# A table scan by matmul, cut into 7 slices of 14 rows on 128 partitions, with 68 of 448 lookups scanned

## The chip, the cores and the metric

The kernel runs on one core of one Trainium2 chip. The metric is the device time of one execution in microseconds (us). A core has five engines that run side by side, each in its own order: TensorE (PE in the profile; its weight loads are PEld), VectorE (DVE), ScalarE (ACT), GpSimd (POOL) and SyncE (SP). They wait for each other through semaphores. TensorE's clock has two levels, 1.2 and 2.4 GHz; the profile shows which one was granted.

## The reference

28 embedding rows of 64 numbers are looked up for each of 2048 samples: one of a user table, one of an item table (125,000 rows each), 26 of sparse tables of 12,500 rows. They are put side by side (1792 numbers) and go through a small network.

```python
ue = user_emb[user_ids]
ie = item_emb[item_ids]
se = jax.vmap(lambda t, idx: t[idx], in_axes=(0, 1), out_axes=1)(sparse_tables, sparse_features)
se = se.reshape(se.shape[0], -1)
concat = jnp.concatenate([ue, ie, se], axis=-1)
h = jax.nn.relu(concat @ W1 + b1)          # hidden = 128
raw = h @ W2 + b2
return jax.nn.sigmoid(raw)
```

## The kernel before

The 2048 samples are 16 tiles of 128; the 28 looked-up columns are 14 chunks of two. A lookup of one column for one tile (448 in all) is made in one of two ways.

**Gather.** 388 lookups are indirect DMAs that GpSimd issues, one after another (L207), into the buffers `x0` to `x3`, a ring over the chunks.

**Scan.** 60 lookups (tables 25, 24 and 23 for all 16 tiles, table 22 for 12; the list `SCANS`) are made with matmuls against a whole table. The table is loaded by SyncE (L198) with 100 rows to a partition on 125 partitions, in 10 slices of 10 rows (640 numbers). ScalarE rounds each slice to `high` (L349), VectorE takes the rest, `low` (L248). TensorE spreads the wanted row numbers of a tile over the partitions (`spread_ps`, L391), VectorE compares them with the partition's own numbers and makes 10 masks of 125x128 (L256), and TensorE multiplies each mask with the `high` and the `low` slice, in two halves of 320 columns for two banks `pick_ps0` and `pick_ps1` (L405): 10 x 2 x 2 = 40 matmuls a scan. VectorE multiplies each half with a one-hot row (`select`, L268, into `picked`) and adds up 10 candidates (`add_up`, L277).

**Jobs.** What is looked up is turned by TensorE, four tiles of a chunk at once (`turn`, L428, into `xt_ps`), copied by ScalarE (`move`, L357) and multiplied with W1 (`multiply`, L436, into one of four banks `h_ps0` to `h_ps3`, one for each quad of tiles). There are 59 such jobs; the last quad that is gathered is cut into four single tiles. A planner at the top of the function (constants `SCAN_US`, `GROUP_US`, `GATHER_US`, `LEAD_US`) decides behind which scan each job goes, at most two behind one scan; the rest, six jobs, follows when all scans are done. At the end come ReLU (L362), 32 matmuls with one column for the second layer (L465) and the sigmoid.

**Waits that matter.** Scan n+1 may start when both halves of scan n were read by `select` (`picked_read`). A new table's `high` slice k may be written when the last scan of the old table has used slice k (`slice_used`), and VectorE makes nine of ten `low` slices of the new table ahead of the last `select` of the old one. A table's first scan waits slice by slice for `low_ready`.

Of the kernel before, what the change touches and what calls it, by code (L numbers as in the profile page):

```python
# [13 lines left out]
P = 128  # L14
# [6 lines left out]
MASKS = 3  # L21


SCANS = [(25, 16), (24, 16), (23, 16), (22, 12)]

REST_BEFORE = 5

REACH = 10
MAGIC = 12582912.0

SCAN_US, GROUP_US, GATHER_US, LEAD_US = 6.2, 1.8, 1.25, 14.0
# [7 lines left out]
def rec_mlp(nc, user_ids, item_ids, sparse_ids, user_emb, item_emb, sparse_tables, W1, b1, W2, b2,  # L39
# [29 lines left out]
    rest = [(f, t) for f, count in SCANS for t in range(count, tiles)]  # L69


    ready = []
    for c in range(gathered_chunks):
        for q in range(quads):
            at = LEAD_US + GATHER_US * (per_chunk * TOGETHER * (c * quads + q + 1) + len(rest) * (c >= REST_BEFORE))
            if (c, q) == (gathered_chunks - 1, quads - 1):
                ready += [(at, 0, (c, q * TOGETHER + t, 1)) for t in range(TOGETHER)]
            else:
                ready.append((at, 0, (c, q * TOGETHER, TOGETHER)))
    for c in range(gathered_chunks, chunks):  # L80
        for q in range(quads):
            tile = range(q * TOGETHER, (q + 1) * TOGETHER)
            need = [scan_at[f, t] for f in (per_chunk * c - 2, per_chunk * c - 1) for t in tile if (f, t) in scan_at]
            ready.append((0.0, max(need) + 1, (c, q * TOGETHER, TOGETHER)))
    jobs, after = [], [[] for _ in scan]
    now = LEAD_US
    for n in range(len(scan)):
        now += SCAN_US
        for _ in range(2):
            may = [r for r in ready if r[0] <= now and r[1] <= n]  # L90
            if may:
                ready.remove(may[0])
                jobs.append(may[0][2])
                after[n].append(len(jobs) - 1)
                now += GROUP_US
    ready.sort(key=lambda r: (r[0] > 0, r[0], r[1]))
# [4 lines left out]
    opens = [min(job_at[c, t] for c in range(chunks) for t in range(q * TOGETHER, (q + 1) * TOGETHER)) for q in range(quads)]  # L101
    closes = [max(job_at[c, t] for c in range(chunks) for t in range(q * TOGETHER, (q + 1) * TOGETHER)) for q in range(quads)]
    close_order = sorted(range(quads), key=lambda q: closes[q])
    assert all(jobs[j][2] == TOGETHER for j in opens)

    with ExitStack() as ctx:
# [14 lines left out]
        field_rows = sb("field_rows", [P, tiles, fields], U32)  # L121
        wanted = sb("wanted", [P, tiles, len(SCANS)])
# [7 lines left out]
        held = sb("held", [P, slices])  # L130
# [8 lines left out]
        x_scan = [sb(f"x_scan{c}", [P, tiles, P]) for c in range(scanned_chunks)]  # L139
        xt = [sb(f"xt{k}", [P, TOGETHER * P]) for k in range(2)]  # L140
        table = sb("table", [holders, slices, cols])
        high = sb("high", [holders, slices, cols], F32R)
        low = sb("low", [holders, slices, cols], F32R)
        mask = [sb(f"mask{m}", [holders, slices, P], F32R) for m in range(MASKS)]
# [39 lines left out]
        def x_of(c):  # L184
            return x[c % RING] if c < gathered_chunks else x_scan[c - gathered_chunks]
# [319 lines left out]
```

## Time and profile before

| what | us |
|---|---|
| median of 3 runs | 511.17 (510.27 to 511.81) |
| the profiled execution | 511.8 |
| its span, first to last instruction | 510.0 |
| TensorE busy in it | 454.1 |
| GpSimd busy in it | 373.0 |
| VectorE busy in it | 248.7 |
| ScalarE busy in it | 63.5 |

The mean granted clock of TensorE was 0.976 of full speed. The span is what the rows below divide; 1.8 us of the execution's time lie outside it. Matmuls are pipelined, so a busy time of one includes the time in which the next already runs; distances between starts tell the pace. Times are from the span's start.

### The profile page before, as it was taken

The numbers are of one execution on the slowest core, as the hardware profiler recorded it, in microseconds if no ns is written. First come the engines' busy times: TensorE is split into PE (matmuls) and PEld (weight loads), VectorE is DVE, ScalarE is ACT, GpSimd is POOL, SyncE is SP. The second block draws the span as 40 slices with busy tenths as digits, with TensorE's granted clock in tenths as the row PEclk, the third lists the DMA queues.
The fourth block names the chain that finished last, engine by engine and source line by source line (L and its number), as shares of the span: only waits on it lengthen the run. The fifth ranks groups of instructions, "written<-read, shape, count | busy, mean of one in ns | idle before, by whom it ended". The sixth has DMA issues, their size and how long they took to land.

```text
span 510.0 us, 6924 instructions
## 1 busy us (share of the span) xinstructions
PE 454.1 (89%) x2834; PEld 417.4 (82%) x2834; DVE 248.7 (49%) x298; ACT 63.5 (12%) x106; POOL 373.0 (73%) x392
## 2 busy tenths in 40 slices
PE   0069999999979999999898999999999899998986
PEld 0059899899969988988797889898989788897975
DVE  4445445544494544535529454445547645255130
ACT  0320000000050001000005000000004110000022
POOL 5777777777777777777777777777777777777750
PEclk9987999999998999999999999999999899999998
DMA  7545533333244534422234542233343433333330
GB/s 157 138 144 147 130 28 28 26 28 26 28 62 147 120 26 29 27 28 27 27 28 68 148 114 26 28 28 26 27 29 25 27 26 28 27 28 27 27 25 1
DMA packets 20751, 27.20 MB, mean 53 GB/s; under 512 B 7464, under 2 KB 9512, under 8 KB 20720
## 3 DMA queue, kind: packets, MB, share of 16 engines
q0 software_dynamic: 12416, 12.74, 30.6%
q1 hardware_dynamic: 5488, 12.82, 6.6%
q10 hardware_dynamic: 2816, 1.21, 1.1%
q8 instruction: 22, 0.36, 0.3%
q14 instruction: 9, 0.07, 0.0%
HBM read 26.73 MB, written 0.01 MB: 52 GB/s over the span
## 4 chain that ended last, share of the span: by engine, by line
PE 86%; SPq 4%; issue 3%; DMA 3%; DVE 2%; ACT 2%
PE pick_ps L405 70%; PE h_ps L436 11%; PE xt_ps L428 5%; SPq L198 4%; DMA table<-L_rec_sparse_tables_dram 3%; DVE picked L268 2%; ACT xt L357 1%; PE spread_ps L465 1%; PE spread_ps L391 1%; DVE low L248 0%; ACT high L349 0%; SPq L191 0%; ACT y L381 0%
## 5 line engine op out<-in xcount | busy, mean ns | idle before, releaser
L207 POOL DMA_INDIRECT x<-L_rec_sparse_tables_dram,field_rows x352 | 336.1, 955 | 107.3 <-issue 106.7
L405 PE MATMUL pick_ps<-high,mask 125*128 125x320 f32 x1200 | 365.0, 319 | 25.8 <-DVE picked L268 9.5
L405 PE MATMUL pick_ps<-low,mask 125*128 125x320 f32 x1200 | 359.2, 314 | 0.0
L405 PEld LDWEIGHTS pick_ps<-high,mask 125*128 125x128 f32 x1200 | 230.7, 192 | 29.7 <-issue 24.3
L405 PEld LDWEIGHTS pick_ps<-low,mask 125*128 125x128 f32 x1200 | 231.1, 193 | 0.0
L268 DVE TENSOR_TENSOR picked<-pick_ps,one_hot 128x320 f32<-128x320 f32 x120 | 53.4, 486 | 222.9 <-PE pick_ps L405 222.8
L256 DVE TENSOR_TENSOR mask<-spread_ps,held 125x1280 fp32r<-125x1280 f32 x60 | 88.9, 1481 | 0.0
L357 ACT COPY xt<-xt_ps 128x512 f32<-128x512 f32 (+1 forms) x59 | 33.3, 564 | 412.2 <-PE xt_ps L428 412.1
L277 DVE TENSOR_REDUCE x_scan<-picked 128x64 f32<-128x640 f32 x60 | 77.2, 1287 | 2.0
L436 PE MATMUL h_ps<-xt,w 128*128 128x512 f32 (+1 forms) x118 | 61.4, 602 | 8.2 <-ACT xt L357 8.2
L428 PEld LDWEIGHTS xt_ps<-eye,x 128*128 128x128 f32 x192 | 23.9, 141 | 24.5 <-issue 24.5
L248 DVE TENSOR_TENSOR low<-table,high 125x640 fp32r<-125x640 f32 x40 | 30.6, 819 | 13.4 <-ACT high L349 13.4
L391 PE MATMUL spread_ps<-eye_r,reach_of 128*125 128x128 f32 x60 | 14.3, 238 | 19.8 <-DVE eye_r L299 10.9
L428 PE MATMUL xt_ps<-eye,x 128*128 128x128 f32 x192 | 29.3, 273 | 0.0
L391 PEld LDWEIGHTS spread_ps<-eye_r,reach_of 128*125 128x125 f32 x60 | 11.6, 193 | 20.1 <-DVE eye_r L299 10.9
L349 ACT CAST high<-table 125x640 fp32r<-125x640 f32 x40 | 26.2, 723 | 13.5 <-DMA table<-L_rec_sparse_tables_dram 13.4
L436 PEld LDWEIGHTS h_ps<-xt,w 128*128 128x128 f32 x118 | 18.0, 191 | 11.8 <-ACT xt L357 11.8
L207 POOL DMA_INDIRECT x<-in_L_rec_user_emb_dram,pair_rows x16 | 15.8, 987 | 7.6 <-issue 4.6
L207 POOL DMA_INDIRECT x<-in_L_rec_item_emb_dram,pair_rows x16 | 17.1, 1066 | 4.9 <-issue 4.9
L428 PEld LDWEIGHTS xt_ps<-eye,x_scan 128*128 128x128 f32 x32 | 4.0, 141 | 4.2 <-issue 4.2
L428 PE MATMUL xt_ps<-eye,x_scan 128*128 128x128 f32 x32 | 4.8, 273 | 0.0
L207 POOL DMA_INDIRECT x_scan<-L_rec_sparse_tables_dram,field_rows x4 | 3.8, 945 | 1.2 <-issue 1.2
(25 smaller groups left out, 18.7 us busy)
## 6 DMA issues: line engine op xcount, KB each, us to landing
table<-L_rec_sparse_tables_dram SPq DMA_DIRECT2D x40, 312.5 KB
x<-L_rec_sparse_tables_dram,field_rows POOLq DMA_INDIRECT x352, 3.4
w<-in_L_rec_W_dram ACTq DMA_DIRECT2D x1, 896.0 KB, 22.5
x<-in_L_rec_user_emb_dram,pair_rows POOLq DMA_INDIRECT x16, 4.2
x<-in_L_rec_item_emb_dram,pair_rows POOLq DMA_INDIRECT x16, 4.3
field_ids<-n_r_sparse_features_dram ACTq DMA_DIRECT2D x1, 208.0 KB, 5.1
eye<-eye_dram ACTq DMA_DIRECT2D x1, 64.0 KB, 3.6
x_scan<-L_rec_sparse_tables_dram,field_rows POOLq DMA_INDIRECT x4, 3.8
```

Source lines behind the costliest of these rows:

```text
L198: sp.dma_start(table[:, k, :], rows[:, k * cols:(k + 1) * cols]).then_inc(table_loaded[k], DMA_INC)
L207: nc.gpsimd.indirect_dma_start(out=to, out_offset=None, in_=source, in_offset=bass.IndirectOffsetOnAxis(ap=rows, axis=0), element_offset=o ...
L248: nc.vector.tensor_tensor(low[:, k, :], table[:, k, :], high[:, k, :], ALU.subtract).then_inc(low_ready, 1)
L256: nc.vector.tensor_tensor(mask[m % MASKS][:], spread_ps[:holders, :P].unsqueeze(1).broadcast_to([holders, slices, P]), held[:holders, :].u ...
L268: nc.vector.tensor_tensor(picked[n % 2][:, s, :], pick_ps[k][:, :half].rearrange("p (s e) -> p s e", e=emb), one_hot[:, t, a, s].unsqueeze ...
L277: nc.vector.tensor_reduce(x_of((f + 2) // per_chunk)[:, t, at:at + emb], picked[n % 2][:].rearrange("p s e -> p e s"), AXIS.X, ALU.add).th ...
L349: nc.scalar.copy(high[:, k, :], table[:, k, :]).then_inc(high_ready, 1)
L357: nc.scalar.copy(xt[j % 2][:, :size], xt_ps[:, :size]).then_inc(moved, 1)
L391: nc.tensor.matmul(spread_ps[:holders, :P], reach_of[:, t, a:a + 1].broadcast_to([P, holders]), eye_r[:], start=True, stop=True).then_inc( ...
L405: mm = nc.tensor.matmul(pick_ps[b][:, :half], mask[n % MASKS][:, k, :], part[:, k, b * half:(b + 1) * half], start=(k == 0 and part is hig ...
L428: mm = nc.tensor.transpose(xt_ps[:, t * P:(t + 1) * P], x_of(c)[:, first + t, :], eye[:])
L436: nc.tensor.matmul(h_ps[q][:, at:at + count * P], w1[:, c, :], xt[j % 2][:, :count * P], start=(j == opens[q]), stop=(job_at_end(j, q))).t ...
```

## The change

The tables lie on 128 partitions with 98 rows to a partition (the last one holds 54), in 7 slices of 14 rows, so a slice is 896 numbers and a half is 448 columns. A scan is 7 x 2 x 2 = 28 matmuls of 448 columns. The list `SCANS` has table 22 for all 16 tiles and table 21 for 4: 68 scans, 380 gathers. `picked` is laid out with the 14 candidates innermost, so `select` writes with a step of 14 numbers and `add_up` reads without a step. The loads of a slice are cut by partitions into 112 and 16 (15 for the slices that the last partition lacks; a short one of its own for the slice that it holds in part), and GpSimd first clears what the last partition doesn't hold. W1 and the small weights are loaded by SyncE behind the first table. The first three tiles are scanned together, slice by slice, with `h_ps0` to `h_ps3` as the banks of the second and third. From then on a scan's first matmul into a bank waits for that bank's `select` alone, and at most one job goes behind a scan. Three of the four second-layer pieces move in between the last jobs.

```diff
-SCANS = [(25, 16), (24, 16), (23, 16), (22, 12)]
+SCANS = [(25, 16), (24, 16), (23, 16), (22, 16), (21, 4)]
-REACH = 10
+REACH = 14
+SLICES = 7
+SPREAD = 112
-SCAN_US, GROUP_US, GATHER_US, LEAD_US = 6.2, 1.8, 1.25, 14.0
+SCAN_US, GROUP_US, GATHER_US, LEAD_US = 5.8, 1.4, 1.25, 13.0
...
-        picked = [sb(f"picked{k}", [P, REACH, emb]) for k in range(2)]
+        picked = [sb(f"picked{k}", [P, emb, REACH]) for k in range(2)]
...
+        def load_parts(k):
+            rows = min(REACH, in_last - k * REACH)
+            if rows == REACH:
+                return [(0, SPREAD, REACH), (SPREAD, P, REACH)]
+            return [(0, SPREAD, REACH), (SPREAD, P - 1, REACH)] + [(P - 1, P, rows)] * (rows > 0)
+        def banks_of(n):
+            return pick_ps if n == 0 or n >= FIRST else h_ps[2 * n - 2:2 * n]
...
-                    sp.dma_start(table[:, k, :], rows[:, k * cols:(k + 1) * cols]).then_inc(table_loaded[k], DMA_INC)
+                    for first, end, rows in load_parts(k):
+                        sp.dma_start(table[first:end, k, :rows * emb], table_rows(f, first, end, k, rows)).then_inc(table_loaded[k], DMA_INC)
...
+            nc.gpsimd.memset(table[P - 32:, :, :].rearrange("p k c -> p (k c)")[:, in_last * emb:], 0.0).then_inc(tail_clear, 1)
...
+            def scan_slice(n, k):
+                for b in range(2):
+                    if k == 0 and n >= FIRST:
+                        pe.wait_ge(picked_read, (2 * (n - 1) if n > FIRST else 0) + b + 1)
+                    for part in (high, low):
+                        mm = nc.tensor.matmul(banks_of(n)[b][:, :half], mask[n % MASKS][:, k, :], part[:, k, b * half:(b + 1) * half],
+                                              start=(k == 0 and part is high), stop=(k == SLICES - 1 and part is low))
+            def scan_first():
+                for k in range(SLICES):
+                    pe.wait_ge(low_ready, k + 1)
+                    for n in range(FIRST):
+                        if k == 0:
+                            pe.wait_ge(mask_ready, n + 1)
+                        scan_slice(n, k)
...
             for j in left:
                 multiply(j - 1)
                 turn(j)
+                for q in close_order[:-1]:
+                    if relu_behind[q] == j - 1:
+                        head(q)
```

TensorE at its start, before: three spreads of row numbers, and then one scan with mask 0.

```order
L391 MATMUL spread_ps<-eye_r,reach_of 125x128 x3
L405 MATMUL pick_ps0<-high,mask0 128x320
L405 MATMUL pick_ps0<-low,mask0 128x320
L405 MATMUL pick_ps1<-high,mask0 128x320
L405 MATMUL pick_ps1<-low,mask0 128x320
```

The same place in the changed kernel: four spreads, then slice 0 for three scans with masks 0, 1 and 2.

```order
L436 MATMUL spread_ps<-eye_r,reach_of 128x128 x4
L446 MATMUL pick_ps0<-high,mask0 128x448
L446 MATMUL pick_ps0<-low,mask0 128x448
L446 MATMUL pick_ps1<-high,mask0 128x448
L446 MATMUL pick_ps1<-low,mask0 128x448
L446 MATMUL h_ps0<-high,mask1 128x448
L446 MATMUL h_ps0<-low,mask1 128x448
L446 MATMUL h_ps1<-high,mask1 128x448
L446 MATMUL h_ps1<-low,mask1 128x448
L446 MATMUL h_ps2<-high,mask2 128x448
L446 MATMUL h_ps2<-low,mask2 128x448
```

Scans 1 and 2 moved into the time of scan 0, at 12 matmuls a slice in place of 4.

VectorE at its start, before: masks and `low` slices in turn, behind `one_hot`.

```order
L305 TENSOR_TENSOR one_hot<-within,numbers 128x640
L256 TENSOR_TENSOR mask<-spread_ps,held 125x1280
L248 TENSOR_TENSOR low<-table,high 125x640 x3
L256 TENSOR_TENSOR mask<-spread_ps,held 125x1280
L248 TENSOR_TENSOR low<-table,high 125x640 x3
L256 TENSOR_TENSOR mask<-spread_ps,held 125x1280
L248 TENSOR_TENSOR low<-table,high 125x640 x4
```

The same place in the changed kernel.

```order
L287 TENSOR_TENSOR low<-table,high 128x896
L296 TENSOR_TENSOR mask<-spread_ps,held 128x896 x3
L287 TENSOR_TENSOR low<-table,high 128x896
L296 TENSOR_TENSOR mask<-spread_ps,held 128x896
L287 TENSOR_TENSOR low<-table,high 128x896 x5
L348 SCALAR_TENSOR_TENSOR within<-reach_f,wanted 128x80
L352 TENSOR_TENSOR one_hot<-within,numbers 128x1120
```

Three masks stand behind the first `low` slice, and `one_hot` moved behind all of them.

TensorE behind its last scan, before: six jobs are left, and all 32 matmuls of the second layer (the x16 row stands for two instructions each) come last.

```order
L436 MATMUL h_ps2<-xt0,w1 128x512
L428 MATMUL xt_ps<-eye,x3 128x128
L436 MATMUL h_ps3<-xt1,w1 128x128
L428 MATMUL xt_ps<-eye,x3 128x128
L436 MATMUL h_ps3<-xt0,w1 128x128
L428 MATMUL xt_ps<-eye,x3 128x128
L436 MATMUL h_ps3<-xt1,w1 128x128
L428 MATMUL xt_ps<-eye,x3 128x128
L436 MATMUL h_ps3<-xt0,w1 128x128
L465 MATMUL spread_ps<-w2_col,relu_h 128x1 x16
```

The same place in the changed kernel, where five jobs are left.

```order
L496 MATMUL h_ps0<-xt0,w1 128x512
L485 MATMUL xt_ps<-eye,x_kept0 128x128
L521 MATMUL spread_ps<-w2_col,relu_h 128x1 x8
L496 MATMUL h_ps3<-xt1,w1 128x128
L485 MATMUL xt_ps<-eye,x_kept0 128x128
L521 MATMUL spread_ps<-w2_col,relu_h 128x1 x4
L496 MATMUL h_ps3<-xt0,w1 128x128
L485 MATMUL xt_ps<-eye,x_kept0 128x128
L496 MATMUL h_ps3<-xt1,w1 128x128
L485 MATMUL xt_ps<-eye,x_kept0 128x128
L496 MATMUL h_ps3<-xt0,w1 128x128
L521 MATMUL spread_ps<-w2_col,relu_h 128x1 x4
```

Three quarters of the second layer moved up between the single tiles.

## Rows read from the trace of the kernel before

**Rows 1.** The page, part 1: busy us (share of the span) xinstructions.

```profile
PE 454.1 (89%) x2834; PEld 417.4 (82%) x2834; DVE 248.7 (49%) x298; ACT 63.5 (12%) x106; POOL 373.0 (73%) x392
```

**Rows 2.** Chain that ended last, 120 to 200 us: start, us, what.

```profile
128.27 5.87 PE pick_ps L405 x40
...
135.55 5.87 PE pick_ps L405 x40
...
148.76 3.53 issue
152.29 8.70 PE pick_ps L405 x40
...
176.95 5.59 PE pick_ps L405 x38
...
183.59 6.11 PE pick_ps L405 x40
...
193.35 5.87 PE pick_ps L405 x40
```

**Rows 3.** The same chain at the two later changes of table.

```profile
277.13 2.18 issue
...
398.87 7.62 PE pick_ps L405 x40
```

**Rows 4.** The same chain, where the fourth scan (scan 3) begins.

```profile
56.65 5.59 PE pick_ps L405 x38
```

**Rows 5.** Timeline of TensorE: start, us, instruction; half clock, then full clock.

```profile
25.87 0.47 PE L405 MATMUL pick_ps<-high,mask 125*128 125x320 f32 x1
...
28.00 0.47 PE L405 MATMUL pick_ps<-high,mask 125*128 125x320 f32 x1
...
239.75 0.31 PE L405 MATMUL pick_ps<-low,mask 125*128 125x320 f32 x1
...
244.44 0.31 PE L405 MATMUL pick_ps<-low,mask 125*128 125x320 f32 x1
...
484.95 1.02 PE L436 MATMUL h_ps<-xt,w 128*128 128x512 f32 x2
...
485.81 0.60 PE L428 MATMUL xt_ps<-eye,x 128*128 128x128 f32 x4
```

**Rows 6.** Timeline at the start: first spread, and `high` slices 8 and 9.

```profile
10.91 0.47 PE L391 MATMUL spread_ps<-eye_r,reach_of 128*125 128x128 f32 x1 [10.91 <-DVE eye_r L299]
...
33.31 0.72 ACT L349 CAST high<-table 125x640 fp32r<-125x640 f32 x1 [1.93 <-DMA table<-L_rec_sparse_tables_dram]
...
35.89 0.72 ACT L349 CAST high<-table 125x640 fp32r<-125x640 f32 x1 [1.86 <-DMA table<-L_rec_sparse_tables_dram]
```

**Rows 7.** DMA queues, part 3: packets, MB, share of 16 engines' span.

```profile
q1 hardware_dynamic: 5488, 12.82, 6.6%
```

**Rows 8.** Groups by line and form: count | busy us, mean ns | idle before, releasers.

```profile
L256 DVE TENSOR_TENSOR mask<-spread_ps,held 125x1280 fp32r<-125x1280 f32 x60 | 88.9, 1481 | 0.0
L277 DVE TENSOR_REDUCE x_scan<-picked 128x64 f32<-128x640 f32 x60 | 77.2, 1287 | 2.0
...
L268 DVE TENSOR_TENSOR picked<-pick_ps,one_hot 128x320 f32<-128x320 f32 x120 | 53.4, 486 | 222.9 <-PE pick_ps L405 222.8
...
L248 DVE TENSOR_TENSOR low<-table,high 125x640 fp32r<-125x640 f32 x40 | 30.6, 819 | 13.4 <-ACT high L349 13.4
```

**Rows 9.** GpSimd's gathers as a group; landing (issues: KB, median us); the last one.

```profile
L207 POOL DMA_INDIRECT x<-L_rec_sparse_tables_dram,field_rows x352 | 336.1, 955 | 107.3 <-issue 106.7 <-PE xt_ps L428 0.6
...
x<-L_rec_sparse_tables_dram,field_rows POOLq DMA_INDIRECT x352, 3.4
...
493.25 0.95 POOL L207 DMA_INDIRECT x<-L_rec_sparse_tables_dram,field_rows  x1 [0.30 <-issue]
```

**Rows 10.** Timeline at the end: last single tile turned, second layer.

```profile
502.54 0.27 PE L428 MATMUL xt_ps<-eye,x 128*128 128x128 f32 x1
...
503.49 4.34 PE L465 MATMUL spread_ps<-w_col,relu_h 128*128 128x1 f32 x32
```

More of the change, by code:

```diff
@@ L68, in rec_mlp, with fields_of, scans_for, gathers_for @@
     last_of_table = {n for n, (a, t) in enumerate(scan) if t == SCANS[a][1] - 1}
[L69 to L84, printed above, removed]
+    def fields_of(c):
+        return [per_chunk * c - 2 + n for n in range(per_chunk)]
+    def scans_for(c, first, count):
+        return [scan_at[f, t] for f in fields_of(c) for t in range(first, first + count) if (f, t) in scan_at]
+    def gathers_for(c, first, count):
+        return [(f, t) for t in range(first, first + count) for f in fields_of(c) if (f, t) not in scan_at]
+    parts = [(c, q * TOGETHER, TOGETHER) for c in range(chunks) for q in range(quads)]
+    final = max(n for n, part in enumerate(parts) if gathers_for(*part))
+    parts[final:final + 1] = [(parts[final][0], parts[final][1] + t, 1) for t in range(TOGETHER)]
+    ready, count = [], 0
+    for part in parts:
+        count += len(gathers_for(*part))
+        ready.append((LEAD_US + GATHER_US * count if gathers_for(*part) else 0.0, max(scans_for(*part), default=-1) + 1, part))
     jobs, after = [], [[] for _ in scan]
@@ L88, in rec_mlp @@
         now += SCAN_US
[L89 to L96, printed above, removed]
+        may = [r for r in ready if r[0] <= now and r[1] <= n and n >= FIRST - 1]
+        if may:
+            ready.remove(may[0])
+            after[n].append(len(jobs))
+            jobs.append(may[0][2])
+            now += GROUP_US
+    ready.sort(key=lambda r: (r[0], r[1]))
     left = range(len(jobs), len(jobs) + len(ready))
@@ L138, in rec_mlp @@
         x = [sb(f"x{r}", [P, tiles, P]) for r in range(RING)]
-        x_scan = [sb(f"x_scan{c}", [P, tiles, P]) for c in range(scanned_chunks)]
+        x_kept = [sb(f"x_kept{c}", [P, tiles, P]) for c in range(kept)]
         xt = [sb(f"xt{k}", [P, TOGETHER * P]) for k in range(2)]
[L141 to L144, printed above, removed]
-        picked = [sb(f"picked{k}", [P, REACH, emb]) for k in range(2)]
+        table = sb("table", [P, SLICES, cols])
+        high = sb("high", [P, SLICES, cols], F32R)
+        low = sb("low", [P, SLICES, cols], F32R)
+        mask = [sb(f"mask{m}", [P, SLICES, P], F32R) for m in range(MASKS)]
+        picked = [sb(f"picked{k}", [P, emb, REACH]) for k in range(2)]
         relu_h = sb("relu_h", [P, B])
@@ L158, in rec_mlp @@
         head_loaded = sem("head_loaded")
[L159 removed]
+        tail_clear = sem("tail_clear")
+        table_loaded = [sem(f"table_loaded_{k}") for k in range(SLICES)]
         pair_rows_ready = sem("pair_rows_ready")
@@ L316, in _ @@
                 if split:
-                    for k in range(slices - 1):
+                    for k in range(SLICES - 1):
                         low_part(scan[n][0] + 1, k)
@@ L368, in _ @@
                 if n in last_of_table and n + 1 < len(scan):
-                    for k in range(slices):
+                    for k in range(SLICES):
                         high_part(scan[n][0] + 1, k)
@@ L454, in _, with head @@
                     turn(j)
+            def head(q):
+                pe.wait_ge(relu_ready, close_order.index(q) + 1)
+                pe.wait_ge(mask_ready, len(scan))
+                for t in range(q * TOGETHER, (q + 1) * TOGETHER):
+                    mm = nc.tensor.matmul(spread_ps[:, t:t + 1], relu_h[:, t * P:(t + 1) * P], w2_col[:], start=True, stop=True)
+                if q == close_order[-1]:
+                    mm.then_inc(raw_ready, 1)
             for j in left:
```

243 lines of the change are left out of this document (125 added, 118 removed).

## The prediction

> **What bounds the kernel now.** I read the page's busy times first, then the chain of work that ended last, then timelines where the chain shows something. TensorE is busy 454.1 us of 510.0, VectorE for half of it [rows 1], and the chain is TensorE nearly throughout. It has a beat: a scan of 40 matmuls takes 5.87 us, and with one job behind it (two matmuls of 512 columns, four turns, the spread of the next rows) the next scan starts 7.28 us after this one (128.27 and 135.55 [rows 2]), so a job and its surroundings cost 1.41. Without a job the next scan still starts 6.65 us after (176.95 to 183.59, where the 38 matmuls and the 6.11 show the wait for `select`), so such a scan has 0.79 of stall. A second job behind one scan costs 2.24: from 183.59 to 193.35 are 9.76 us, 0.24 of them belonging to that later count, less 7.28. The reader is to see second how near GpSimd is: its last gather starts at 493.25 and lands some 3.4 later [rows 9], while the turn of the last single tile is at 502.54 [rows 10]. TensorE ends last, with some 6 us of room on the other side. A gain on TensorE counts until GpSimd is met.
>
> **1. Columns of a scan.** Before, 32 starts from 239.75 to 244.44 give 146.5 ns a matmul of 320 columns at 2.4 GHz [rows 5]; 320 columns need 133.3, so 13.2 are over. At 1.2 GHz eight starts from 25.87 to 28.00 give 266 ns, which is 320 / 1.2 with nothing over. The two f32 matmuls of 512 columns, each twice through, take 0.86 us from 484.95 to 485.81, where 2048 / 2.4 is 0.853: 3 ns over each. What the 13 ns are isn't shown, and 448 columns aren't in the trace. The floor is 448 / 2.4 = 187, the top is 146.5 x 1.4 = 205, and 13 ns added to each matmul gives 200. Two rows of three show no excess that grows with columns or passes; a stream that is long against what stands between two matmuls hides it. I take 190 (187 and the f32 row's 3), so 28 x 0.190 = 5.32 us a scan, and keep 187 and 205 as ends. From scan 3 on there were 57 scans, 57 x 5.86 = 334.0; now 65 x 5.32 = 345.8: **+11.8**.
>
> The Trainium skill (TensorE: Matmul & The Clock Gate, "Wait — 56ns, not 53.3ns?") gives a matmul at full clock N / 2.4 plus a fixed 2.5 ns, at half clock nothing more. The half-clock row agrees, the full-clock row of 320 columns doesn't (146.5 against 135.8). By the page a scan would be 28 x 189.2 = 5.30 us, an estimate; by the row's excess kept whole, 5.60.
>
> **2. Start.** Scan 3 began at 56.65 [rows 4]. The slices then came 2.6 us apart (33.31, 35.89 [rows 6]), 320 kB each, 123 GB/s. The loads' queue moved 12.82 MB in 6.6% of 16 x 510 engine-us, 23.8 GB/s an engine [rows 7]: the loads ran as on five engines. Parts of 112 and 16 partitions go evenly on 16; I take three times the rate or more, so the 3.2 MB are there by 14 us and VectorE paces instead. The first spread stood at 10.91 [rows 6]; it stays about there, since it waits for the same constants. VectorE then makes a `low` slice (819 ns x 1.4 = 1.15), three masks (1.48 x 0.7 = 1.04 each) [rows 8]; the first mask is there at 13.6. TensorE takes 12 matmuls a slice: the first 12 at half clock 4.5 us, then 6 x 12 x 0.190 = 13.7, above VectorE's 1.15 a slice. With 0.7 for the first job's turn, scan 3 starts at 32.5: **-24.1**. If the loads go no faster, slice 6 comes at 36 as before and scan 3 starts at 40.5 (-16).
>
> The Trainium skill (DMA: Bandwidth & Descriptors, "Why a DMA increments its semaphore by 16 and not by 1") says that a transfer uses the largest number of engines up to 16 that divides its outer sizes: 5 for 125 partitions, 16 for 112. The queue's row agrees with the 5.
>
> **3. Jobs.** By the planner's lists, 44 first jobs and 7 second ones stood behind scans from scan 3 on, 44 x 1.41 + 7 x 2.24 = 77.7; now 53, all first, 74.7: **-3.0**. Scans without job that aren't at a change of table: 12 x 0.79 = 9.5 before, 10 now. `select` grows from 486 to some 620 ns [rows 8], but only its first half is waited for: stall some 0.6, 6.0: **-3.5**.
>
> **4. Changes of table.** Three before: stalls 3.53 [rows 2], 2.18 [rows 3] and another like it, 7.9 in all; half-clock time behind them 8.70 - 5.87 and 7.62 - 5.87, 4.6. Now four, two with a job ahead. Ahead of `select` stand six `low` slices of 1.15 in place of nine of 0.82: 6.9 against 7.4, so the stall stays about 2.4 with a job and 3.7 without, 12.2; half clock behind the two long ones 2.8 each, behind the others 1 each, 7.6. In all 19.8 - 12.5: **+7.3**. Queued behind the waiting `select` on VectorE are the last `low` slice, `add_up` and the next mask; TensorE needs that mask only a scan later.
>
> **5. End.** One quad fewer is left (2.24). Of the 32 matmuls with one column (4.34 us [rows 10]) 24 move in between the single tiles, where TensorE waits for ScalarE's copies only 0.3 to 0.6 at a time, so little is hidden, some 0.2: **-2.4**.
>
> **6. GpSimd.** Its pitch is (336.1 + 107.3) / 352 = 1.26 us a gather [rows 9]. Eight fewer: -10.1; the clearing of the last partition's rest and both id loads on one queue: +0.5. The last gather starts at 483.7 and lands at 487.1. From the turn of the last tile to the end were 7.5 us, less the moved 24 x 0.136 = 3.3: 4.2. GpSimd alone would end the span at 491.3. Clearing lies beside the wait for ids; SyncE's slices 3 to 6 wait for it, at the most 2 us and under cover of slices 0 to 2.
>
> **Sum.** 510.0 + 11.8 - 24.1 - 3.0 - 3.5 + 7.3 - 2.4 = 496.1 of span, above GpSimd's 491.3. With 1.8 outside it, and the profiled execution 0.6 above the median: **497 us**. Its own range is 491 (GpSimd's end, 187 ns) to 504.
>
> **Rivals.**
>
> A, slower: **the 13 ns are paid by every matmul of 448 columns too.** 65 x 28 + 84 = 1904 matmuls turn each ns into 1.9 us. At 200 ns a scan is 5.60, less than 5.86, but eight more are made: 497 + 19 = 516, a little less where stalls shrink, 515; at 205, 525. It decides from 197.5 ns on, where the sum reaches 511. For it: the full-clock row is the only one of this kind of matmul at this clock, and weight loads follow each other faster elsewhere (32 in 4.34 us, 136 ns [rows 10], one column each), so the pair isn't bound by them alone. Against it: the two rows without excess.
>
> B: **`select` slows since it writes with a step.** `add_up` read with a step of 64 numbers and took 1287 ns for 640, 2.0 ns each, where `select` took 486 for 320 [rows 8]. If the step costs as much in a write, `select` takes 0.95 instead of 0.62; 10 stalls and 4 changes grow by 0.7 each, and behind a job the second bank's `select` ends as late as TensorE comes to it (some 0.05 x 53): 12 in all, **509**; with A, 525 and over. `add_up`'s gain from it lies on VectorE, which waits anyway.
>
> The Trainium skill (SBUF — State Buffer, "Door 1: The DMA port swizzle") says that accesses which leave a 16-byte line each time pay a penalty. `add_up`'s row agrees for reads; no row here shows a write.
>
> C: **the split loads go no faster** (bound by memory, or gathers in the way): start -16 and not -24, **505**.
>
> **Chances.** Forecast 0.43, A 0.27, B 0.14, C 0.08, others 0.08. The range holds 8 in 10 from 491 to 520: left out are A's upper part, B with A, and a few in 100 below. A measurement of this kernel can tell 0.3% from no change, so 509.6 and 512.7 are the bounds of same. Faster: forecast 0.42, C 0.07, half of B, a little of A and others, 0.62. Same: 0.09. Slower: most of A, a part of B, others, 0.29.
>
> **What would show it.** Step 1: distance of two starts of 448 columns, 190 or 200. Step 2: the seventh `high` slice written by 18 us, scan 3 at 32 to 34. Steps 3 and 4: a beat of 6.7 us with a job, 5.9 without, stalls of 2 to 4 us at four changes of table. `select` near 620 ns, `add_up` near or under 1.3 us. Step 6: last gather at 484; if TensorE's single tiles then wait for gathers, the kernel is at GpSimd's bound. The prediction is wrong if the pace is above 195, or if TensorE waits for `select` behind a job.

## The result, and the profile after

| | us |
|---|---|
| kernel before, median of 4 runs beside it | 510.72 (509.63 to 511.81) |
| changed kernel, median of 4 runs | 522.78 (521.18 to 524.34) |
| ratio, 95% interval | 1.0236 (1.0191 to 1.0281) |
| span of the profiled execution | 522.6 |

The forecast was 497.0 with a range of 491 to 520; the kernel came out above the range. Run once more beside the kernel before, it gave 521.72 with a ratio of 1.0201 (1.0152 to 1.025; experiment e8 below). It is slower, by about 2%. In all the experiments' runs the kernel before took 509.5 to 515.2 us, at a mean granted clock of 0.983 in the shortest and 0.970 in the longest, so a difference of 2 or 3 us between two experiments decides nothing by itself.

The page, busy times, the loads' queue and the clock in 40 slices (they answer to [rows 1, 7]):

```profile
PE 490.0 (94%) x2346; PEld 420.5 (80%) x2346; DVE 296.3 (57%) x322; ACT 68.3 (13%) x102; POOL 372.8 (71%) x385
q1 hardware_dynamic: 8242, 16.95, 12.7%
PEclk9999999998999999998999999997999999998997
```

TensorE is busy 36 us longer than before, in a span 12.6 us longer, so it waits less. The queue moved 16.95 MB in 12.7% of 16 engines' span, some 16 GB/s an engine where it was 23.8. ScalarE gets the seven slices of 459 kB 1.8 us apart (7.00 to 17.68, below), some 257 GB/s, which is what 16 engines at 16 GB/s would move; this is an estimate.

VectorE's groups by line and form, as in [rows 8]: count, busy us, mean ns, idle before.

```profile
L308 DVE TENSOR_TENSOR picked<-pick_ps,one_hot 128x448 f32<-128x448 f32 x132 | 112.4, 926 | 205.0 <-PE pick_ps L446 205.0
L316 DVE TENSOR_REDUCE x_kept<-picked 128x64 f32<-128x896 f32 x68 | 73.8, 1085 | 2.2
L296 DVE TENSOR_TENSOR mask<-spread_ps,held 128x896 fp32r<-128x896 f32 x68 | 73.3, 1080 | 0.0
L287 DVE TENSOR_TENSOR low<-table,high 128x896 fp32r<-128x896 f32 x35 | 36.1, 1084 | 1.4 <-ACT high L391 1.4
```

`select` (L308) takes 926 ns; the forecast had 620. `add_up` (L316) dropped from 1287 to 1085 ns, though it adds 896 numbers and not 640. Masks (L296) and `low` slices (L287) are within 0.07 us of the forecast's 1.04 and 1.15.

The chain that ended last, 120 to 200 us (start, us, what), beside [rows 2]:

```profile
125.61 7.10 PE pick_ps L446 x26
...
140.21 0.93 DVE picked L308
...
141.18 5.63 PE pick_ps L446 x26
...
148.22 5.68 PE pick_ps L446 x28
...
155.30 5.68 PE pick_ps L446 x28
```

A scan takes 5.67 to 5.68 us in place of the 5.32 forecast, and with a job the next starts 7.08 after (148.22 to 155.30): the job's 1.41 is as it was. At 140.21 TensorE waits for a `select` where no job lies between. The 26 matmuls from 125.61, at 7.10 us, follow a change of table, in part at half clock.

TensorE's timeline tells the pace of 448 columns, the start and the end; single rows, with the idle time ahead in brackets:

```profile
29.67 0.45 PE L446 MATMUL pick_ps<-high,mask 128*128 128x448 f32 x1
...
140.50 0.44 PE L446 MATMUL pick_ps<-high,mask 128*128 128x448 f32 x1 [0.64 <-DVE picked L308]
...
148.26 0.36 PE L446 MATMUL pick_ps<-low,mask 128*128 128x448 f32 x1
...
150.69 0.36 PE L446 MATMUL pick_ps<-low,mask 128*128 128x448 f32 x1
...
242.31 0.63 PE L446 MATMUL pick_ps<-high,mask 128*128 128x448 f32 x1 [3.35 <-DVE picked L308]
...
506.20 1.02 PE L496 MATMUL h_ps<-xt,w 128*128 128x512 f32 x2
...
518.50 1.87 PE L521 MATMUL spread_ps<-w_col,relu_h 128*128 128x1 f32 x8 [0.84 <-ACT relu_h L404]
```

From 148.26 to 150.69 are 12 starts: **202.5 ns** a matmul at 2.4 GHz. Scan 3 starts at 29.67. At 242.31, a change of table, the scan waited 3.35 us for `select`. Behind the last scan (506.20) come 16.4 us of jobs, second layer and store. GpSimd and ScalarE, same view:

```profile
7.00 0.94 ACT L391 CAST high<-table 128x896 fp32r<-128x896 f32 x1
...
17.68 0.95 ACT L391 CAST high<-table 128x896 fp32r<-128x896 f32 x1 [1.20 <-DMA table<-L_rec_sparse_tables_dram]
...
489.14 0.95 POOL L251 DMA_INDIRECT x_kept<-L_rec_sparse_tables_dram,field_rows  x1 [0.30 <-issue]
```

The seventh `high` slice is written at 17.68 (18 forecast). The last gather is issued at 489.14 (483.7 forecast), 29 us before TensorE's last row: GpSimd does not bound this kernel.

**The account**, forecast 496.1 of span, measured 522.6:

| term | forecast | measured | miss |
|---|---|---|---|
| 65 scans | 65 x 5.32 = 345.8 | 65 x 5.67 = 368.6 | +22.8 |
| 10 scans without job, stall | 6.0 | 10 x 1.26 = 12.6 | +6.6 |
| first scans: scan 4 follows scan 3 after 8.15, not 7.08 | 0 | 1.1 | +1.1 |
| changes of table | 19.8 | 4.5 + 5.3 + 6.4 + 3.9 = 20.1 | +0.3 |
| 53 jobs | 74.7 | 74.7 | 0 |
| scan 3 starts | 32.5 | 29.67 | -2.8 |
| end, and what the terms leave over | | | -1.5 |

Together +26.5. The 1.26 is (6.62 + 7.39 - 7.08 - 5.67): the scan without job is followed after 6.62, and the scan behind it, late for its second bank, after 7.39. The first matmuls of three scans, the first without a job behind it:

```profile
87.49 0.45 PE L446 MATMUL pick_ps<-high,mask 128*128 128x448 f32 x1
...
94.11 0.44 PE L446 MATMUL pick_ps<-high,mask 128*128 128x448 f32 x1 [0.64 <-DVE picked L308]
...
101.50 0.45 PE L446 MATMUL pick_ps<-high,mask 128*128 128x448 f32 x1
```

The four changes of table are not the same in every execution: in e8, the same kernel, they cost 17.4 us and not 20.1 (the first scan of the fifth table was followed after 7.40 us there, and after 8.80 here), which is most of the difference between the two spans, 519.2 and 522.6.

### The profile page after: what moved, and what is told of

It is laid out like the page before. It is cut to its first block, busy times and chain, and to the rows that moved or that the text cites. A ratio compares the mean times of both kernels' runs of the same rounds, so it can differ in the third digit from the quotient of the medians.

```text
span 522.6 us, 6035 instructions
## 1 busy us (share of the span) xinstructions
PE 490.0 (94%) x2346; PEld 420.5 (80%) x2346; DVE 296.3 (57%) x322; ACT 68.3 (13%) x102; POOL 372.8 (71%) x385
## 3 DMA queue, kind: packets, MB, share of 16 engines
q1 hardware_dynamic: 8242, 16.95, 12.7%
HBM read 29.67 MB, written 0.01 MB: 57 GB/s over the span
## 4 chain that ended last, share of the span: by engine, by line
PE 84%; DVE 10%; issue 3%; DMA 1%; ACT 1%; SPq 0%; DVEq 0%; ACTq 0%
PE pick_ps L446 68%; PE h_ps L496 9%; DVE picked L308 4%; DVE low L287 4%; PE xt_ps L485 4%; PE h_ps L446 2%; DVE mask L296 1%; DMA table<-L_rec_sparse_tables_dram 1%; PE spread_ps L521 1%; PE spread_ps L436 1%; ACT xt L399 0%; ACT high L391 0%; ACT relu_h L404 0%; SPq L237 0%; SPq L228 0%
## 5 line engine op out<-in xcount | busy, mean ns | idle before, releaser
L446 PE MATMUL pick_ps<-high,mask 128*128 128x448 f32 x924 | 349.7, 378 | 20.1 <-DVE picked L308 17.6
L446 PE MATMUL pick_ps<-low,mask 128*128 128x448 f32 x924 | 342.5, 371 | 0.0
L308 DVE TENSOR_TENSOR picked<-pick_ps,one_hot 128x448 f32<-128x448 f32 x132 | 112.4, 926 | 205.0 <-PE pick_ps L446 205.0
L446 PEld LDWEIGHTS pick_ps<-high,mask 128*128 128x128 f32 x924 | 176.9, 191 | 42.5 <-issue 23.0
L446 PEld LDWEIGHTS pick_ps<-low,mask 128*128 128x128 f32 x924 | 177.1, 192 | 13.3
L316 DVE TENSOR_REDUCE x_kept<-picked 128x64 f32<-128x896 f32 x68 | 73.8, 1085 | 2.2
L296 DVE TENSOR_TENSOR mask<-spread_ps,held 128x896 fp32r<-128x896 f32 x68 | 73.3, 1080 | 0.0
L287 DVE TENSOR_TENSOR low<-table,high 128x896 fp32r<-128x896 f32 x35 | 36.1, 1084 | 1.4 <-ACT high L391 1.4
L251 POOL DMA_INDIRECT x_kept<-L_rec_sparse_tables_dram,field_rows x28 | 28.5, 1019 | 8.5 <-issue 8.5
L391 ACT CAST high<-table 128x896 fp32r<-128x896 f32 x35 | 30.6, 938 | 13.1 <-PE pick_ps L446 8.0
L251 POOL DMA_INDIRECT x<-in_L_rec_user_emb_dram,pair_rows x16 | 16.4, 1022 | 5.8 <-issue 4.6
## 6 DMA issues: line engine op xcount, KB each, us to landing
w<-in_L_rec_W_dram SPq DMA_DIRECT2D x1, 896.0 KB, 12.7
```

The lines of the kernel that those rows point to most:

```text
L251: nc.gpsimd.indirect_dma_start(out=to, out_offset=None, in_=source, in_offset=bass.IndirectOffsetOnAxis(ap=rows, axis=0), element_offset=o ...
L287: nc.vector.tensor_tensor(low[:, k, :], table[:, k, :], high[:, k, :], ALU.subtract).then_inc(low_ready, 1)
L296: nc.vector.tensor_tensor(mask[m % MASKS][:], spread_ps[:, at:at + P].unsqueeze(1).broadcast_to([P, SLICES, P]), held[:].unsqueeze(2).broa ...
L308: nc.vector.tensor_tensor(picked[n % 2][:, :, s].rearrange("p e s -> p s e"), banks_of(n)[k][:, :half].rearrange("p (s e) -> p s e", e=emb ...
L316: nc.vector.tensor_reduce(place(SCANS[a][0], t), picked[n % 2][:], AXIS.X, ALU.add).then_inc(selected, 1)
L391: nc.scalar.copy(high[:, k, :], table[:, k, :]).then_inc(high_ready, 1)
```

## The experiments

All ratios are to the kernel before on the same chip, by medians, with a 95% interval. Theory 1: the 448-column pace (rival A) carries the miss, and `select`'s step (rival B) comes on top. Against it stood that loads, jobs or table changes cost more than forecast.

**e1: `picked` laid out as before**, the rest as changed.

```diff
-        picked = [sb(f"picked{k}", [P, emb, REACH]) for k in range(2)]
+        picked = [sb(f"picked{k}", [P, REACH, emb]) for k in range(2)]
...
-                nc.vector.tensor_tensor(picked[n % 2][:, :, s].rearrange("p e s -> p s e"),
+                nc.vector.tensor_tensor(picked[n % 2][:, s, :],
```

> The changed kernel with the layout of picked as before the change: select writes without a step, add_up reads with a step of 64 numbers. Theory (the write's step is what makes select 926 ns): select falls to 620 (486 ns x 448/320 less the fixed part), add_up rises to 1.8 us (1287 x 1.4), the stall of a scan without job falls from 1.26 to 0.7 us (10 of them), each of four changes of table gains 0.6, the time falls by 6 to 10 us to 513 to 517. Rival (the longer select is paid by something else, such as the PSUM read, and not by the step): select stays above 850 ns, the time stays at 523 or rises.

518.02 us, 1.0132 (1.0074 to 1.0191), a microsecond above what was expected.

```profile
L308 DVE TENSOR_TENSOR picked<-pick_ps,one_hot 128x448 f32<-128x448 f32 x132 | 76.2, 619 | 185.3 <-PE pick_ps L446 185.3
L316 DVE TENSOR_REDUCE x_kept<-picked 128x64 f32<-128x896 f32 x68 | 119.3, 1755 | 2.2
```

`select` falls to the 619 ns forecast, `add_up` rises to 1755, and the scan without job is followed after 6.32, then 7.14: a stall of 0.71 in place of 1.26. The ten stalls alone make that 5.5 us, and the medians differ by 4 to 5, though the interval touches that of e8. So the step in the write costs some 5 us of the whole, less than the forecast's 12 for rival B: behind a job, TensorE never waited for the second `select` (7.08 in both kernels). The kernel stays slower than the one before, so this is not the main cause.

**e2 and e3: 64 and 60 scans.** Only the list differs.

```diff
-SCANS = [(25, 16), (24, 16), (23, 16), (22, 16), (21, 4)]
+SCANS = [(25, 16), (24, 16), (23, 16), (22, 16)]
```

(e3: `(22, 12)` as the last.)

> The changed kernel without the four lookups in table 21: 64 scans, 384 gathers, three changes of table. Theory (TensorE's matmuls are the bound, 202.5 ns a matmul of 448 columns): 4 x 28 x 0.2025 = 22.7 us and one change of table (4 us) less on TensorE, 496; GpSimd's last gather 5 us later, which ends the span near 496 too: 495 to 500. Rival (GpSimd's gathers bound the changed kernel, the eight added scans pay for themselves): no faster than 522.

> The changed kernel with the 60 scans of the kernel before (tables 25, 24, 23 for 16 tiles and 22 for 12), 388 gathers. Theory: TensorE would be done by 473, so the gathers bound: 388 x 1.26 us, landing and the last tile's chain, 500 to 505; the single tiles then wait for gathers. That would put the optimum of the number of scans at 64. Rival (something else than the number of scans and the pace holds the changed kernel, such as the clock or the start): above 508.

e2: 504.79 us, 0.9855 (0.9799 to 0.9911). e3: 513.33 us, 1.003 (1.0004 to 1.0056). TensorE's timeline of e2, then of e3:

```profile
486.81 1.12 PE L485 MATMUL xt_ps<-eye,x 128*128 128x128 f32 x4 [4.29 <-DMA x<-L_rec_sparse_tables_dram,field_rows]
```

```profile
464.90 1.11 PE L485 MATMUL xt_ps<-eye,x 128*128 128x128 f32 x4 [7.51 <-DMA x<-L_rec_sparse_tables_dram,field_rows]
...
494.87 1.11 PE L485 MATMUL xt_ps<-eye,x 128*128 128x128 f32 x4 [5.49 <-DMA x<-L_rec_sparse_tables_dram,field_rows]
```

e2 came 5 to 10 us above its expectation and e3 8 to 13, beyond the 508 that stood for its rival. The trace still shows what the theory said: in e3 TensorE waits four times for gathers, 25.2 us in all, and its clock falls to 1.2 GHz. What both expectations had too low was the end: from the start of the last gather (496.44 in e3, 493.42 in e2) to the end of the span are 14.3 and 10.4 us. With 60 scans GpSimd ends the kernel, with 68 TensorE does.

**e4 and e9: the paces by themselves.** Streams of 40 matmuls and little else; neither computes a lookup or the network.

```python
for width in WIDTHS:
    for i in range(EACH):
        mm = nc.tensor.matmul(banks[i % 2][:, :width], eye_r[:], wide[:, :width], start=(i < 2), stop=(i >= EACH - 2))
```

> Not the computation: no lookup and no network is computed. TensorE makes 40 f32r matmuls in a row, each with its own weight load, for 448, 128, 256, 320, 384, 448 and 512 columns, then 20 f32 matmuls of 256 and of 512 columns; then VectorE multiplies 448 numbers from PSUM into SBUF with a write step of 1, 2, 4, 8, 14 and 16 numbers, the same from SBUF with these steps in the read, and adds up 64 x 14 numbers without and with a step of 64. Theory 1 (a fixed excess for each matmul, 13 ns, over columns / 2.4): 200 ns at 448, 226.5 at 512. Theory 2 (excess in proportion, 10%): 205 at 448, 235 at 512. Theory 3 (a floor of 146 ns for the pair of weight load and matmul): 190 at 448, 146 at 256. Write step: 14 costs 0.3 us more than 1 if select's 926 ns are the step's; from which step on it costs is open.

> A kernel of nothing but measured streams (it computes no lookup and no network): 40 float32r matmuls each of 416, 432, 440, 448, 456, 464 and 480 columns, then 448 into a single bank, 448 from an operand that begins 64 columns later, 40 bf16 matmuls each of 256, 448 and 512 columns, 20 float32 ones of 448. In the runs so far 448 columns took 202 to 206 ns, where 13.3 ns over columns / 2.4 would be 200. Theory 1, the 13.3 ns belong to the float32r matmul and nothing else counts: 186.6, 193.3, 196.6, 200, 203.3, 206.6, 213.3 ns; 448 the same into one bank and from the shifted operand. Theory 2, something falls due at 448 columns alone: 448 stands 2 to 6 ns above the line of its neighbours, and the shifted operand tells whether it goes with the width or the address. bf16: 16 over (as float32r does) if the excess belongs to a weight load ahead of each matmul, 2.5 to 3 over (as float32 does) if it belongs to float32r.

Some groups by form of e4 (L69 float32r), then of e9 (L71 and L75 float32r, the latter from the shifted operand, L78 bf16). Busy time over the count is the pace, plus some 0.16 us in all for the last one's drain.

```profile
L69 PE MATMUL bank<-wide,eye_r 128*128 128x512 f32 x40 | 9.3, 390 | 0.0
L69 PE MATMUL bank<-wide,eye_r 128*128 128x384 f32 x40 | 7.1, 334 | 0.0
```

```profile
L71 PE MATMUL bank<-wide,eye_r 128*128 128x448 f32 x40 | 8.3, 365 | 0.0
L75 PE MATMUL bank<-wide,eye_r 128*128 128x448 f32 x40 | 8.3, 365 | 0.0
L71 PE MATMUL bank<-wide,eye_r 128*128 128x432 f32 x40 | 8.0, 358 | 0.0
L78 PE MATMUL bank<-wide_b,eye_b 128*128 128x448 bf16 x40 | 7.7, 352 | 0.0
```

From start to start at full clock, float32r took 120, 146.5, 173.4 and 226.7 ns for 256, 320, 384 and 512 columns: columns / 2.4 and 13.3 at each of these lengths (at 128 columns it took 110 to 112, 57 over). bf16 took 109.2, 189.2 and 215.8 for 256, 448 and 512: 2.5 over. So the 13 ns are no gap that a long stream hides, and they come with float32r. Whether they lie in its matmul or in its weight load isn't shown: each of these matmuls loads weights, and the loads differ too.

```profile
L78 PEld LDWEIGHTS bank<-wide_b,eye_b 128*128 128x128 bf16 x120 | 11.7, 98 | 8.8 <-issue 0.2
...
L75 PEld LDWEIGHTS bank<-wide,eye_r 128*128 128x128 f32 x40 | 7.5, 188 | 0.6
```

A load takes 188 ns for float32r and 98 for bf16, and no run made float32r matmuls without one. Between 432 and 480 columns e9 has 15 to 18 over (195.4 at 432, 202.7 at 448, 208.4 at 456, 217.1 at 480), the same into one bank and from the shifted operand. In e4 the same 40 matmuls of 448 columns took 206.7, 20 over, so this excess isn't one fixed number even for one width. So of e9's two theories neither held in full: 448 stands above the line of 384 and 512, but with its neighbours. Why is open.

The Trainium skill (TensorE: Matmul & The Clock Gate, "Wait — 56ns, not 53.3ns?") gives N / 2.4 plus 2.5 ns. e9's bf16 rows agree with that to the tenth, and every float32r row at full clock here disagrees.

The same kernel e4 measured VectorE multiplying 448 numbers into every first, second, fourth number, and the two ways of summing:

```profile
82.41 0.62 DVE L88 TENSOR_TENSOR spaced<-bank,wide_f 128x448 f32<-128x448 f32 x1
...
84.38 0.62 DVE L88 TENSOR_TENSOR spaced<-bank,wide_f 128x448 f32<-128x448 f32 x1
...
85.70 0.95 DVE L88 TENSOR_TENSOR spaced<-bank,wide_f 128x448 f32<-128x448 f32 x1
...
112.88 1.09 DVE L98 TENSOR_REDUCE summed<-spaced 128x64 f32<-128x896 f32 x1
114.00 1.65 DVE L101 TENSOR_REDUCE summed<-spaced 128x64 f32<-128x896 f32 x1
```

A write with step 1 or 2 took 0.62 us, with step 4 already 0.95, with 8, 14 and 16 0.91 to 0.96; reads with the same steps came out alike within 0.01. The Trainium skill (SBUF — State Buffer, "Door 1: The DMA port swizzle") puts the free reach at four float32 numbers, a line of 16 bytes with at least two hits. Step 2, two hits to a line, was free here; step 4, one hit to a line, paid the whole price, in writes as in reads. That bears out the two hits, and not a free step of four.

**e5: both at once**, 64 scans and the plain write.

> The changed kernel with the fifth table left out (64 scans) and with picked laid out as before (select writes without a step, add_up reads with one). If what was found apart adds up: select near 620 ns, a scan without job followed after 6.4 us and not 6.9 (some 12 such places), the gain on the 64-scan kernel 3 to 5 us: 500 to 502 us, ratio 0.978. Rival: with 64 scans GpSimd's last gathers end the kernel (there one wait of 4.3 us for a gather showed), so that time won on TensorE turns into a longer wait there: 503.5 to 505, ratio 0.985, with the waits for gathers grown by what the scans gained.

505.54 us, 0.9886 (0.985 to 0.9922): the rival held, half a microsecond above its range. TensorE's timeline, and GpSimd's last gather:

```profile
477.19 0.66 PE L485 MATMUL xt_ps<-eye,x 128*128 128x128 f32 x4 [2.74 <-DMA x<-L_rec_sparse_tables_dram,field_rows]
...
487.19 1.12 PE L485 MATMUL xt_ps<-eye,x 128*128 128x128 f32 x4 [6.59 <-DMA x<-L_rec_sparse_tables_dram,field_rows]
...
493.79 0.94 POOL L251 DMA_INDIRECT x<-L_rec_sparse_tables_dram,field_rows  x1 [0.30 <-issue]
```

What the scans gained turned into longer waits: the last scan starts 5.8 us earlier than in e2 (460.96 for 466.79), and TensorE waits 2.74 and 6.59 for gathers where it was 4.29.

**e6: the kernel before with split loads**, and **e7: the changed kernel with its loads cut at 125 partitions** and not at 112.

```diff
-                    sp.dma_start(table[:, k, :], rows[:, k * cols:(k + 1) * cols]).then_inc(table_loaded[k], DMA_INC)
+                    for first, end in ((0, 112), (112, holders)):
+                        sp.dma_start(table[first:end, k, :], rows[first:end, k * cols:(k + 1) * cols]).then_inc(table_loaded[k], DMA_INC)
```

```diff
-SPREAD = 112
+SPREAD = 125
```

> The kernel before, with each load of a slice in two parts, 112 and 13 partitions; nothing else differs. If the loads alone held the first scan (its tenth high slice at 35.9 us), the tenth slice is there by 18 to 22 us, scan 3 starts 8 to 15 us earlier than at 56.65 (VectorE's first masks and low slices become the limit), and the kernel takes 500 to 504 us, ratio 0.98 to 0.985. Rival: VectorE and the scans of the first tiles, one after another, hold the start: scan 3 at 52 or later, 507 to 511 us; or GpSimd, whose last gather stays at 493, then ends the kernel: not under 502.

> The changed kernel with each load of a slice cut into parts of 125 and 3 partitions in place of 112 and 16; nothing else differs. If the even spread over the queues' engines is what brought the start forward, the slices of 448 kB now come at the old rate, some 3.6 us apart (123 GB/s), the seventh high slice at 29 to 34 us in place of 17.7, scan 3 at 33 to 38 in place of 29.7, and the kernel takes 4 to 8 us more than the changed one, 527 to 530. Rival: TensorE's work on the first three tiles (12 matmuls a slice, 2.4 us) is the limit of the start and the loads are hidden behind it: under 1 us more, 522 to 524.

e6: 508.55 us, 0.9945 (0.9921 to 0.9968). The chain by engine, and TensorE where scan 3 starts and at the end:

```profile
POOL 42%; PE 37%; issue 15%; DMA 5%; DVE 1%; ACTq 0%; ACT 0%; POOLq 0%
```

```profile
44.90 0.39 PE L406 MATMUL pick_ps<-high,mask 125*128 125x320 f32 x1
...
486.88 1.12 PE L429 MATMUL xt_ps<-eye,x 128*128 128x128 f32 x4 [1.81 <-DMA x<-L_rec_sparse_tables_dram,field_rows]
...
498.08 6.83 PE L466 MATMUL spread_ps<-w_col,relu_h 128*128 128x1 f32 x32
```

Scan 3 starts 11.5 us earlier: its first matmul before stood at 56.40 (the 56.65 of [rows 4] is its third). The span shrinks by 2.9 and the time by half a per cent, so the start went as expected and the whole as the rival had it. The last gather is where it was (493.24, [rows 9]), TensorE now waits for it, and the 32 matmuls of the second layer run at half clock, 6.83 us for 4.34 [rows 10]. Of an earlier start alone the kernel before could keep almost nothing.

e7: 534.88 us, 1.0448 (1.0396 to 1.05), 13 us over e8. ScalarE's last two slices and TensorE's scan 3:

```profile
31.73 0.94 ACT L391 CAST high<-table 128x896 fp32r<-128x896 f32 x1 [3.21 <-DMA table<-L_rec_sparse_tables_dram]
36.06 0.94 ACT L391 CAST high<-table 128x896 fp32r<-128x896 f32 x1 [3.39 <-DMA table<-L_rec_sparse_tables_dram]
```

```profile
41.15 0.45 PE L446 MATMUL pick_ps<-high,mask 128*128 128x448 f32 x1
```

Slices come 4.4 us apart on average in place of 1.8, and scan 3 starts 12 us later: more than either expectation. The cut at 112 is worth more than the rest of the start.

**e8: the changed kernel again**, on e5's chip.

> The changed kernel as it is, beside the kernel before and the three kernels below on one chip, so that all differences are read on one chip. Both theories: 520 to 524 us, ratio to the kernel before 1.02 to 1.03; matmuls of 448 columns 202 to 203 ns apart, a scan 5.67 us.

521.72 us, 1.0201 (1.0152 to 1.025); a scan and the pitches away from changes of table repeat to 0.01 us.

**e10: wait for both halves**, and **e11: the first tiles one by one**.

```diff
-                    if k == 0 and n >= FIRST:
-                        pe.wait_ge(picked_read, (2 * (n - 1) if n > FIRST else 0) + b + 1)
+                    if k == 0 and b == 0 and n >= FIRST:
+                        pe.wait_ge(picked_read, (2 * (n - 1) if n > FIRST else 0) + 2)
```

```diff
-                for k in range(SLICES):
-                    pe.wait_ge(low_ready, k + 1)
-                    for n in range(FIRST):
+                for n in range(FIRST):
+                    pe.wait_ge(mask_ready, n + 1)
+                    for k in range(SLICES):
...
                         scan_slice(n, k)
```

> The changed kernel, but a scan's first matmul waits until both halves of the scan before were selected, as in the kernel before. If the second select now ends later than a job (two selects of 926 ns are 1.85 us, a job is 1.41): a scan with job is followed after 7.5 to 7.6 us and not 7.08, a scan without after 7.9 and not 6.62; 53 x 0.45 + 10 x 0.9 + 4 changes x 0.9: 32 to 38 us more, 555 to 560. Rival: VectorE catches up in the job, and only places without job pay: 10 to 14 us more, 532 to 536.

> The changed kernel with the first three tiles scanned one after another (the first of them slice by slice as slices come, then the two others), the loads as changed. If the loads were the gain and the joint scan is worth little: the first scan ends with the seventh slice near 20 us, the two others take 5.7 us each, scan 3 begins at 31 to 32.5 in place of 29.5, the kernel takes 2 to 3 us more: 524 to 525. Rival: the joint scan carries the start (the first scan held by slices and at half clock, the others behind it with stalls): scan 3 at 36 or later, 528 and more.

e10: 547.22 us, 1.0703 (1.0647 to 1.0758). The chain, two scans with a job:

```profile
191.67 5.90 PE pick_ps L446 x28
...
199.06 6.01 PE pick_ps L446 x28
```

The pitch is 7.39 to 7.50 in place of 7.08, and the same where no job lies between; some 25 us by the ratios, between the two expectations. The wait for one bank alone is a part that the changed kernel can't do without: without it two `select` of 926 ns don't fit into a job of 1.41. e11: 527.05 us, 1.0297 (1.024 to 1.0355), scan 3 at 33.02, between the two expectations. By the medians the joint scan is worth 4 to 5 us; the intervals of e8 and e11 overlap a little.

**e12 and e13: TensorE kept busy while it waits at the end**, in the kernel of e5, with matmuls whose result nobody reads.

```diff
+AHEAD = {2: 12, 3: 35}
...
+                for i in range(AHEAD.get(j - left[0], 0)):
+                    nc.tensor.matmul(pick_ps[0][:, :half], mask[0][:, 0, :], high[:, 0, :half], start=True, stop=True)
                 turn(j)
```

(e12: `{3: 12, 4: 35}`.)

> The kernel with 64 scans and picked laid out as before, with 12 and 35 matmuls of 448 columns, whose result nobody reads, where TensorE waited 2.7 and 7.6 us for gathers near the end; nothing else differs. There TensorE fell to half clock (0.5 of full speed in the last two slices of the page) and everything behind the waits ran at 1.2 GHz. If the half clock costs the end: granted clock 0.9 or more in the last slices, the second layer's 8 matmuls 0.95 us and not 1.7 to 1.87, end 2 to 4 us earlier: 501.5 to 503.5, ratio 0.98 to 0.984. Rival: the last gathers (last one at 493.8, landing 497.2) hold the last single tiles, and only what stands behind them gains: 504 to 505.

> The run before put its idle matmuls one gap too late: 12 behind the first long gap (479.3, at half clock already), and 35 ahead of a turn that waited for nothing, 9.7 us on the path. Here the same 12 and 35 stand in the two gaps themselves (474.3 to 476.9, and 479.3 to 487.1). If half clock costs the end of the 64-scan kernel: granted clock 0.9 and more until the end, second-layer pieces of 8 at 0.95 us, the end at 500 to 501.5 instead of 502.1 to 504, 502 to 503.5 us, ratio 0.981 to 0.985. Rival: the last gather (issued at 493.5, landed at 497) holds the last single tile whatever the clock, and what stands behind it gains 1 us at the most: 504.5 to 505, ratio 0.987 to 0.989.

e12: 510.88 us, 0.9994 (0.9967 to 1.0021), a miss of its own making: the 35 stood ahead of a turn that waited for nothing.

```profile
490.04 9.74 PE L532 MATMUL pick_ps<-high,mask 128*128 128x448 f32 x35
```

e13: 505.51 us, 0.9877 (0.9846 to 0.9907), the same as e5. The clock, and TensorE at the end:

```profile
PEclk9999999999999999999899999999899999999995
```

```profile
494.27 0.48 PE L487 MATMUL xt_ps<-eye,x 128*128 128x128 f32 x1 [0.97 <-DMA x<-L_rec_sparse_tables_dram,field_rows]
...
496.58 0.47 PE L487 MATMUL xt_ps<-eye,x 128*128 128x128 f32 x1 [0.68 <-DMA x<-L_rec_sparse_tables_dram,field_rows]
...
499.04 1.87 PE L523 MATMUL spread_ps<-w_col,relu_h 128*128 128x1 f32 x8 [0.84 <-ACT relu_h L406]
```

The clock stays up until the single tiles. These come earlier than in e5, three of the four wait for their own gather, and the clock falls there again. The last gather is issued at 493.14 and lands by 496.5 (3.4 later, as in [rows 9]), and that decides, whatever came before: the rival held.

**e14: 66 scans**, the fifth table for two tiles, plain write.

> The changed kernel with the fifth table scanned for 2 tiles in place of 4 (66 scans, 382 gathers) and picked laid out as before. With 64 scans GpSimd ended the kernel (505.5), with 68 TensorE did (518.0). If a table costs TensorE its change (some 4 us) whatever the count, and each scan 6 to 7 us: 518 less 2 x 6.9, 504 to 506, TensorE and GpSimd then about level. Rival: part of the cost of 68 goes with the change and the left-over jobs and doesn't halve: 508 to 512.

507.42 us, 0.9898 (0.9863 to 0.9934), between the two bands and nearer the rival's. Against e1's 1.0132, two scans fewer save 2.3%, some 12 us where 2 x 6.9 = 13.8 were expected. So most of what a fifth table costs goes by its scans; its change (the last of the four in the account, 3.9 us) comes once.

## Why the prediction was wrong

**Step 1, columns of a scan, failed, by size: the pace was put at 190 ns and is 202.5.** The scan grows by 28 x 12.5 ns = 0.35 us, and 65 of them give 22.8 of the 26.5 us missed. The term was +34.6 and not +11.8. The prediction had the right row, 13.2 ns over at 320 columns and full clock, and set it aside for two rows of another kind: float32, and half clock. The reason given, a long stream hides what stands between two matmuls, was an idea without a row; e4 shows the excess to be the same at 256 and at 512 columns, so length doesn't hide it. Rival A was this case, with its decision point at 197.5 ns; 202.5 lies between its two prices of 515 and 525. The range ended at 520, and the pace alone takes the forecast past that (497 and 12.5 x 1.9 are 521). That the excess is nearer 16 than 13 ns at 448 columns no row before could tell; it is worth 5 us of the 22.8.

**Step 2, start, held**, and was 2.8 us better: seventh slice at 17.68, scan 3 at 29.67. e7 and e11 take out one part each: scan 3 comes 12 us later without the cut at 112, some 4 without the joint scan. Not seen was that the one-hot multiplications of all first scans queue on VectorE behind it, so that scan 4 comes 1.1 late.

**Step 3, jobs, held** to the hundredth (1.41 each). Its **stalls failed**: `select` was put at 620 ns and took 926, rival B. The price per stall was right (0.7 forecast, 0.66 measured), the 53 x 0.05 behind jobs and the four changes weren't there: 6.6 in all and not 12. e1 gives some 5 us of it back.

**Step 4, changes of table, held** (20.1 for 19.8, and 17.4 in e8). **Step 5, end**, is inside what is left over, 1.5 us.

**Step 6, GpSimd, was 5.4 us too early** (last gather 489.14 for 483.7). In the timeline GpSimd's first gather is issued at 4.46 us and not 3.49, behind the clearing and the ids; and gathers that run beside table loads take mostly 1.7 us, 1.77 at the most, and not 0.94. Over all gathers longer than 1 us that excess adds up to 11.5 us, where it was 6.4 before. With 68 scans this cost nothing. But the forecast's floor of 491.3 was wrong by more: it counted 4.2 us from the last tile's turn and 7.6 from the last gather's issue, where e13 has 6.9 (496.58 to the span's end at 503.5) and 10.4 (from 493.14), with TensorE at half clock there. With that end, 489.14 + 10.4 = 499.5 would have been the span even at 190 ns; this is an estimate, no run had that pace, but by it the sum's 496.1 could not have come. The forecast left the half clock of a TensorE that waits for gathers out of this step.

**Where the gain went.** The change brings scan 3 forward by 27 us, makes scans shorter by 0.2 us each (5.87 to 5.67), and spends it on eight more scans at 5.67, each with its surroundings, and on a fourth change of table. Its parts beat the kernel before when the fifth table is left out: **504.79 us, 0.9855** (e2), the lowest median here, though the intervals of e5, e13 and e14 overlap with it. With 60 scans GpSimd holds the end and with 66 and 68 TensorE does; at 64 they end nearly together.

## What to carry to other kernels

Where one kind of operation shows an excess and others don't, take the row of the same type and the same clock, however alone it stands; a price multiplied by 1900 deserves the pessimistic end. Before time is won on one engine, ask where the next one ends, tail included: the loads cut at 112 partitions were worth 13 us where TensorE was last by far (e7), and under 3 where GpSimd was next (e6). Ahead of a strided layout, look which of the two operations is waited for.

## What the runs showed of the hardware

Not expected: float32r matmuls at 2.4 GHz, with a weight load each, cost 13.3 ns over their columns at 256 to 384 and at 512 columns, and 15 to 20 at 432 to 480, while bf16 ones with a weight load each cost 2.5 (e4, e9). VectorE pays some 0.3 us on 448 numbers for a step of 4 to 16 numbers, and nothing for a step of 2, in reads and in writes (e4). GpSimd's gathers slow down beside table loads, from 0.94 to some 1.7 us. And keeping TensorE at 2.4 GHz through two of its waits gave nothing where a transfer held the end (e13).
